# Second clip moved from VectorE to GpSimd, with two of the three stores, and the passed channels spread over fewer steps

**Profile.** How to read it: one execution, slowest core, us unless ns; L and a number is a source line. 1 busy time by engine, 2 the same in 40 slices (tenths; PEclk the granted TensorE clock), 3 DMA queues, 4 the chain that set the end, 5 groups by cost and what they waited for, 6 DMA issues and landing times. The chain is left out here.

```text
span 529.5 us, 6991 instructions
## 1 busy us (share of the span) xinstructions
PE 457.8 (86%) x2616; PEld 253.9 (48%) x2616; DVE 495.2 (94%) x390; ACT 423.9 (80%) x227; POOL 1.3 (0%) x9
## 2 busy tenths in 40 slices
PE   4997988898888888988888899888888988888680
PEld 2454544455545454545444555454544554444340
DVE  5657999999999999999999999999999999999974
ACT  2564989888888898888889988888898888886644
POOL 0000000000000000000000000000000000000000
PEclk9899999999999999999999999999999999999886
DMA  8999888999999999999999999999999999988774
GB/s 308 430 370 340 326 328 315 409 419 421 416 424 432 420 427 413 424 427 413 423 427 426 427 404 413 429 421 415 427 427 424 423 407 433 423 315 315 279 322 182
DMA packets 24424, 206.81 MB, mean 391 GB/s; under 512 B 3296, under 2 KB 3296, under 8 KB 12512
## 3 DMA queue, kind: packets, MB, share of 16 engines
q1 hardware_dynamic: 12352, 103.95, 49.7%
q10 hardware_dynamic: 12064, 102.77, 45.9%
HBM read 103.95 MB, written 102.76 MB: 390 GB/s over the span
## 5 line engine op out<-in xcount | busy, mean ns | idle before, releaser
L433 PE MATMUL conv<-packed,signs 128*128 128x392 f16 x2304 | 413.7, 335 | 54.3 <-DVE main L317 41.9
L433 PEld LDWEIGHTS conv<-packed,signs 128*128 128x128 f16 x2304 | 223.6, 98 | 234.0 <-issue 66.2
L568 ACT ACTIVATE main<-main,t 128x3136 f32<-128x3136 f32 (+1 forms) x34 | 93.7, 2755 | 60.1 <-DVE main L324 60.1
L317 DVE SCALAR_TENSOR_TENSOR main<-conv,t,main 128x1568 f32<-128x1568 f32 x64 | 118.1, 1846 | 7.0 <-PE conv L443 7.0
L324 DVE TENSOR_SCALAR main<-main,t 128x3136 f32<-128x3136 f32 (+1 forms) x66 | 122.7, 1859 | 0.3
L309 DVE SCALAR_TENSOR_TENSOR main<-low_conv,t,main 128x1568 f32<-128x1568 f16 x64 | 118.0, 1843 | 1.9 <-ACT low_conv L503 1.9
L503 ACT ACTIVATE low_conv<-conv 128x1568 f16<-128x1568 f32 x64 | 93.8, 1466 | 16.6 <-PE conv L433 12.4
L549 ACT ACTIVATE high<-main,t 128x3136 f32<-128x3136 f32 x32 | 92.7, 2897 | 12.3 <-DVE main L324 12.3
L302 DVE TENSOR_TENSOR packed<-upper,lower 128x1680 f16<-128x1680 f16 x64 | 66.0, 1031 | 8.1 <-PE conv L433 4.5
L513 ACT ACTIVATE upper<-main,t 128x1624 f16<-128x1624 f32 x31 | 51.1, 1648 | 7.4 <-DMA main<-x 5.4
L443 PE MATMUL conv<-low_conv,unpack 128*128 128x392 f16 x256 | 52.8, 328 | 3.7 <-ACT low_conv L503 3.7
(11 more groups left out here) (39 smaller groups left out, 9.7 us busy)
## 6 DMA issues: line engine op xcount, KB each, us to landing
main<-x SPq DMA_DIRECT2D x31, 1568.0 KB, 12.5
out<-main ACTq DMA_DIRECT2D x30, 1568.0 KB, 12.2
pass<-x SPq DMA_DIRECT2D x32, 784.0 KB, 15.3
main<-x SPq DMA_DIRECT2D x32, 784.0 KB, 8.0
out<-high ACTq DMA_DIRECT2D x32, 784.0 KB, 9.3
out<-pass ACTq DMA_DIRECT2D x32, 784.0 KB, 8.2
out<-main ACTq DMA_DIRECT2D x4, 784.0 KB, 3.3
main<-w SPq DMA_DIRECT2D x2, 576.0 KB, 8.4
```

The source lines that it names most:

```text
L317: nc.vector.scalar_tensor_tensor(out=x_up, in0=bank_view(buffers(k, n)[0]), scalar=gain[:, k:k + 1], in1=x_up, op0=ALU.mult, op1=ALU.add). ...
L433: ins = nc.tensor.matmul(conv[b][:, chunk * BANK:chunk * BANK + CHUNK], signs[k][:, tap * P:(tap + 1) * P], window[:, :, 0:SIDE], start=(t ...
L568: nc.scalar.activation(done, done, ACT.Identity, bias=clip_bias[:, 1:2]).then_inc(out_final, 1)
```

**Timings so far.**

| what | value |
|---|---|
| time, median of 3 runs | 530.99 us (530.37 to 531.41) |
| profiled execution, its own time | 531.57 us |
| its span | 529.5 us |
| busy: TensorE, VectorE, ScalarE, GpSimd | 457.8, 495.2, 423.9, 1.3 us |
| moved to and from HBM | 206.81 MB, mean 391 GB/s |

**Reference program.**

```python
def bconv3x3(x, w):                     # 3x3, padding 1
    return conv(binarize(x), binarize(w))       # binarize: +1 where x >= 0, else -1

x_act, x_idle = x[:, :128], x[:, 128:]
out = hardtanh(bn1(bconv3x3(x_act, w1)) + x_act)
x_idle = x_idle + move0_bias
out = channel_shuffle(concatenate([out, x_idle], axis=1))
x_act2, x_idle2 = out[:, :128], out[:, 128:]
out = hardtanh(bn2(bconv3x3(x_act2, w2)) + x_act2)
x_idle2 = x_idle2 + move1_bias
return channel_shuffle(concatenate([out, x_idle2], axis=1))
```

**Change tried.**

- The clip of the second result leaves VectorE. GpSimd does it in two halves, in place, for all images but the last two. The half of `sum_up` waits until `pack(1)` of the next step has ended, that of `sum_low` until `pack(0)` of the same step has ended; after each of these VectorE goes on with a sum whose first operand lies in PSUM.
- ScalarE adds the last bias and stores the main tile one step later (image c - 4 in place of c - 3).
- GpSimd issues the stores of the high and pass tiles; ScalarE keeps that of the main tile.
- In the loop six pass tiles are loaded, added to and stored in eight steps, in six slots. The rest are done in the last steps, two a step.
- At the start five main tiles are loaded ahead in place of six, and four pass tiles in place of two.

```diff
@@ -34,9 +34,11 @@
 HPIX = HROWS * SIDE
 MAIN_SLOTS = 8
 HIGH_SLOTS = 2
-PASS_SLOTS = 4
+PASS_SLOTS = 6
 AHEAD = 3
-AHEAD_AT_START = 6
+AHEAD_AT_START = 5
+PASS_AT_START = 4
+PASS_TURN = 6
 WARM_UP = 24
 WARM_GAP = 8
@@ -103,8 +105,20 @@
     return c % HIGH_SLOTS, it * (MAIN_SLOTS // HIGH_SLOTS) + c // HIGH_SLOTS
-def pass_slot(it, c):
-    return c % PASS_SLOTS, it * (MAIN_SLOTS // PASS_SLOTS) + c // PASS_SLOTS
+PASS_HEAD_LOADS = {c: (c + PASS_AT_START - 1,) for c in (1, 2, 3, 4)}
+PASS_LOADS = {5: (8,), 6: (9,), 7: (10,), 9: (11,), 10: (12,), 11: (13,)}
+PASS_LAST_LOADS = {5: (8, 9), 6: (10, 11), 7: (12, 13)}
+PASS_HEAD_ADDS = {1: (0, 1), 2: (2, 3), 3: (4, 5)}
+PASS_ADDS = {4: (6,), 5: (7,), 7: (8,), 8: (9,), 9: (10,), 11: (11,)}
+PASS_LAST_ADDS = {4: (6,), 5: (7,), 7: (8, 9), 8: (10, 11), 9: (12, 13)}
+def passes(it, c, head, turn, last):
+    table = turn if not isinstance(it, int) else last if it else head
+    return [(it * PASS_TURN + k, k % PASS_SLOTS, it + k // PASS_SLOTS) for k in table.get(c, ())]
 def binary_block(nc, x, w1, w2, params, out):
@@ -208,12 +224,11 @@
                 src = x[bass.ds(image(it, c), 1), 0:P, :].rearrange("o (a i) q -> (o i) a q", a=2)
                 sp.dma_start(main[slot][:, :], src).then_inc(act_in[slot], 16)
-            def load_pass(it, c, reused=True):
-                slot, turn = pass_slot(it, c)
+            def load_pass(n, slot, turn, reused=True):
                 if reused:
                     sp.wait_ge(pass_out[slot], turn * 16)
-                src = x[bass.ds(image(it, c), 1), P + HALF:2 * P, :].rearrange("o i (h q) -> (o i h) q", h=2)
+                src = x[bass.ds(n, 1), P + HALF:2 * P, :].rearrange("o i (h q) -> (o i h) q", h=2)
                 sp.dma_start(pass_tile[slot][:, :], src).then_inc(pass_in[slot], 16)
             def load_mix(it, c):
@@ -233,14 +248,16 @@
             sp.dma_start(raw_w[1], w2).then_inc(s_w[1], 16)
             for c in range(2, AHEAD_AT_START):
                 load_act(0, c, reused=False)
-                if c - 2 < PASS_SLOTS // 2:
-                    load_pass(0, c - 2, reused=False)
+                load_pass(c - 2, c - 2, 0, reused=False)
+            load_pass(PASS_AT_START - 1, PASS_AT_START - 1, 0, reused=False)
             for it, c in steps(sp.Fori, MAIN_SLOTS, head=MAIN_SLOTS - AHEAD, turns=3, count=IMAGES + 1):
                 peeled = isinstance(it, int) and it == 0
                 leaving = image(it, c - 1)
                 if leaving is not None:
                     load_mix(it, c - 1)
+                for n, slot, turn in passes(it, c, PASS_HEAD_LOADS, PASS_LOADS, PASS_LAST_LOADS):
+                    load_pass(n, slot, turn, reused=not peeled or n >= PASS_SLOTS)
                 ahead = c + AHEAD_AT_START - 1 if peeled and c < MAIN_SLOTS - AHEAD else c + AHEAD
                 if image(it, ahead) is not None and not (peeled and c == 0) and not (peeled and c < MAIN_SLOTS - AHEAD and ahead >= MAIN_SLOTS):
                     if peeled and ahead == MAIN_SLOTS - 1:
@@ -248,13 +265,11 @@
                         sp.wait_ge(s_signs[0], 1)
                         sp.wait_ge(s_signs[1], 1)
                     load_act(it, ahead, reused=not peeled or ahead >= MAIN_SLOTS)
-                if image(it, c + 1) is not None and not (peeled and c + 1 < PASS_SLOTS // 2):
-                    load_pass(it, c + 1, reused=not peeled or c + 1 >= PASS_SLOTS)
             for s in range(HIGH_SLOTS):
                 sp.wait_ge(high_out[s], 16 * (IMAGES // HIGH_SLOTS))
             for s in range(PASS_SLOTS):
-                sp.wait_ge(pass_out[s], 16 * (IMAGES // PASS_SLOTS))
+                sp.wait_ge(pass_out[s], 16 * len(range(s, IMAGES, PASS_SLOTS)))
             for s in range(MAIN_SLOTS):
                 sp.wait_ge(main_out[s], 16 * (IMAGES // MAIN_SLOTS + in_halves(IMAGES - MAIN_SLOTS + s)))
@@ -317,12 +332,12 @@
                 nc.vector.scalar_tensor_tensor(out=x_up, in0=bank_view(buffers(k, n)[0]), scalar=gain[:, k:k + 1], in1=x_up,
                                                op0=ALU.mult, op1=ALU.add).then_inc(up_summed[k], 1)
-            def clip(k, part, *sums):
+            def clip(k, part, *sums, signal=None):
                 for summed, n in sums:
                     dve.wait_ge(summed[k], n + 1)
                 nc.vector.tensor_scalar(part, part, high[:, k:k + 1], low[:, k:k + 1],
-                                        ALU.min, ALU.max).then_inc(clipped[k], 1)
+                                        ALU.min, ALU.max).then_inc(signal or clipped[k], 1)
             for k in (0, 1):
@@ -402,17 +417,15 @@
                     if in_halves(last):
                         sum_low(1, tile, last)
-                        clip(1, rows(tile, HROWS, HROWS), (low_summed, last))
+                        clip(1, rows(tile, HROWS, HROWS), (low_summed, last), signal=clipped_half)
                         sum_up(1, tile, last)
-                        clip(1, rows(tile, 0, HROWS), (up_summed, last))
+                        clip(1, rows(tile, 0, HROWS), (up_summed, last), signal=clipped_half)
                         continue
                     sum_up(1, tile, last)
                     sum_low(1, tile, last)
                 if ahead is not None:
                     scale_lower(ahead)
-                if last is not None:
-                    clip(1, tile[:, :], (low_summed, last), (up_summed, last))
                 if ahead is not None:
                     pack(0, ahead)
                 if now is not None:
@@ -550,34 +555,37 @@
                                          bias=high_add).then_inc(moved, 1)
                 if now is not None:
                     round_low(0, now, reused=not isinstance(now, int) or now > 0)
-                if leaving is not None:
-                    act_engine.wait_ge(moved, leaving + 1)
-                    store_high(leaving, high_slot(it, c - 1)[0])
-                    slot, turn = pass_slot(it, c - 1)
+                for n, slot, turn in passes(it, c, PASS_HEAD_ADDS, PASS_ADDS, PASS_LAST_ADDS):
                     act_engine.wait_ge(pass_in[slot], turn * 16 + 16)
                     nc.scalar.activation(pass_tile[slot][:, :], pass_tile[slot][:, :], ACT.Identity,
                                          bias=pass_add).then_inc(pass_added, 1)
-                if last is not None:
+                done = image(it, c - 4)
+                if done is not None and not in_halves(done):
+                    act_engine.wait_ge(clipped_low, done + 1)
+                    act_engine.wait_ge(clipped[1], done + 1)
+                    tile = main[main_slot(it, c - 4)[0]]
+                    nc.scalar.activation(tile[:, :], tile[:, :], ACT.Identity,
+                                         bias=clip_bias[:, 1:2]).then_inc(out_final, 1)
+                if in_halves(last):
+                    if last == IMAGES - 2:
+                        act_engine.wait_ge(out_final, ended(done))
+                        store_out(done, main_slot(it, c - 4)[0], 0, SIDE)
                     tile = main[main_slot(it, c - 3)[0]]
-                    parts = (rows(tile, HROWS, HROWS), rows(tile, 0, HROWS)) if in_halves(last) else (tile[:, :],)
-                    for part, done in enumerate(parts):
+                    for part, half in enumerate((rows(tile, HROWS, HROWS), rows(tile, 0, HROWS))):
                         if part == 1 and is_last(before):
                             round_low(1, before, reused=True)
-                        act_engine.wait_ge(clipped[1], ended(last, part))
-                        nc.scalar.activation(done, done, ACT.Identity,
+                        act_engine.wait_ge(clipped_half, ended(last, part) - (IMAGES - 2))
+                        nc.scalar.activation(half, half, ACT.Identity,
                                              bias=clip_bias[:, 1:2]).then_inc(out_final, 1)
-                        if in_halves(last):
-                            act_engine.wait_ge(out_final, ended(last, part))
-                            store_out(last, main_slot(it, c - 3)[0], (1 - part) * HROWS, HROWS)
+                        act_engine.wait_ge(out_final, ended(last, part))
+                        store_out(last, main_slot(it, c - 3)[0], (1 - part) * HROWS, HROWS)
                 if before is not None and not is_last(before):
                     round_low(1, before, reused=last is not None)
-                if leaving is not None:
-                    act_engine.wait_ge(pass_added, leaving + 1)
-                    store_pass(leaving, pass_slot(it, c - 1)[0])
-                if last is not None and not in_halves(last):
-                    act_engine.wait_ge(out_final, ended(last))
-                    store_out(last, main_slot(it, c - 3)[0], 0, SIDE)
+                if done is not None and not in_halves(done) and not in_halves(last):
+                    act_engine.wait_ge(out_final, ended(done))
```

(34 more changed lines are left out.)

**Estimate beforehand.** VectorE, full at 15.2 us a step, was to give way to the transfers at 14.4 us, above TensorE's 13.8. 531 - 19 (loop) - 7 (first five images) + 2 (drain and added ScalarE work) = 507 us, range 494 to 526.

**After the run.** Change in run time: -0.47%.

The changed kernel takes 529.09 us (median of 20 runs, 524.42 to 538.29), the kernel before 530.81 us in the same sessions (527.63 to 533.95). The ratio is 0.9953, 95% interval 0.9931 to 0.9976: half a per cent faster, where 4.5% was forecast. The ratio leaves out three slow runs of the changed kernel (533.9 to 538.3 us).

What follows compares the result with a forecast made beforehand.

Steps and rivals of the forecast that it cites:

- The step that failed: In the loop: with VectorE down to 13.3 us, TensorE (13.8 us) and above it the transfers limit the step, 14.4 us.
- The start: First five images, transfers not full (324 GB/s at 60 to 90 us): the step can fall to TensorE's 13.8 us, saving 7 us.
- Transfers as the next limit: In the loop: 6.06 MB an image at the measured 421 GB/s gives a step of 14.4 us.
- GpSimd's clips hide: Each half clip starts beside a PSUM sum of 1.85 us; about 1 us a step is free for any excess.
- The slot that comes free a step later: Main tile's store leaves one step later, so its slot's reload comes closer to when it is wanted: some tenths a step.
- The drain: After the loop: six tiles put off, 9.6 MB, meet room for 9.0 MB; the rest and added ScalarE work cost some 2 us.
- -19 in the loop: 24 steps in the loop save 0.8 us each, 19 us.

**Why the prediction was wrong.**

**Main cause.** The change took 1.9 us a step off VectorE, but a ring of waits with almost the same length stood right behind it: first clip on VectorE, copy to the high tile on ScalarE (2.9 us), load of the mixed channels into the rows just copied (8.2 us to land), threshold on VectorE in the next step, next first clip. In the changed kernel 16 of 24 rounds waited for that load and took 15.4 us on average, seven others took 14.0 to 14.5 us, and the average step fell only from 15.22 to 15.02 us. With the copy and the load cut in two parts that overlap, and nothing else changed, the kernel took 510.4 us in place of 529.1, at a step of 14.37 us; the same cut in the kernel before the change took it to 528.4 from 530.8 us.

**The step that failed.** The prediction said that with VectorE relieved the next limits were TensorE and, above it, the transfers, and gave the step 14.4 us. It looked for the next limit among busy times and never added up the chain of waits from one step to the next. Before the change the load was issued at 211.29 us and wanted at 220.11, 8.8 us later, while its median landing was 8.0 us: 0.8 us of room. The hoped-for step, shorter by 0.8 us, used it up, and in the rounds that waited the load took 7.5 to 9.6 us, 8.85 on average. Why it took longer there than the median before is open. This is a term missing from the sum, worth 0.65 us on each of 24 steps (15.02 - 14.37).

**The start: missed too, and only in part explained.** The prediction took 7 us off ahead of the loop. The clip of image 6 came at 115.3 us, no earlier than before (114.7). With the cut it came at 111.4 us; but the cut brought it from 114.7 to 112.0 us in the kernel before as well, so only 1.2 of these 3.9 us hang on the change, and why the start did not come nearer to the forecast is open.

**Transfers as the next limit: not reached, and not shown.** The prediction's 6.06 MB an image at 421 GB/s gave a step of 14.4 us. With the ring cut the step was 14.37 us at 418 GB/s, as forecast. That does not show that the transfers set it: most of its rounds took 14.02 to 14.46 us without a wait for a load, about as long as the rounds of the changed kernel that did not wait, and VectorE waited 11.0 us for TensorE between 90 and 440 us, against 4.0 us for this load. In the changed kernel the rate was only 393 GB/s between 200 and 321.6 us; that was a result of the long steps and not their cause, since the same bytes in the same queues ran at 418 GB/s once the ring was cut. Who reads the busy share of the DMA engines alone, 0.99 in the one and 1.01 in the other, sees no difference.

**GpSimd's clips hide: right but for five.** The prediction wanted each half clip inside the PSUM sum beside it. A half clip takes 1.66 us and that sum 1.85 us. But GpSimd also issues stores, and in five of 64 cases a store, with the wait ahead of it, put a clip off until it fell beside the sum of the lower half, which reads SBUF alone and then took 2.08 to 3.55 us in place of 1.84. That is 4 us in the whole kernel, and it went away when ScalarE issued the stores. The Trainium skill, page GPSIMD Engine Reference, section 3.1, gives 1.03 cycles an element for short one-input bodies, which at 1.2 GHz is an estimate of 1.35 us for 1568 elements; the trace's 1.66 us is what counts.

**The slot that comes free a step later: seen, but without a price.** The prediction gave it some tenths a step. SyncE did wait 58.2 us for stores between 90 and 440 us. With the store issued 2.4 us sooner the wait fell to 37.6 us and the kernel took 531.8 us, no faster; in the 510.4 us kernel the wait was 69.5 us. A reload three steps ahead can bear it here.

**The drain: about right.** The work after the loop took 3.4 us longer than before (52.8 against 49.4 us from the clip of image 30), forecast 2.

**Sum.** Forecast -19 in the loop, -7 at the start, +2 in the drain; the traces show -4.8, +0.6 and +3.4 us.

**What to carry to other kernels.**

When the fullest engine is relieved, the next limit need not be the next fullest one. Follow one datum from a step to the same place in the next step, add durations and landings, and compare with the step you hope for; a wait that is absent today with 0.8 us of room is there tomorrow. When a DMA load stands in such a ring, cut copy and load into parts so that the consumer of the first part can start; moving the load to another queue made the kernel slower here (543.2 us). And an engine that both issues transfers and computes can be late with its computing: look at the longest instances of what it must hide behind, not only at their mean.

**What was not expected of the hardware.**

- VectorE's packing (two float16 SBUF inputs) took 2.85 us in place of 1.03 when a GpSimd clip of 1.64 us fell on it. With the clips gated to start beside PSUM sums, it kept its 1034 ns. A sum with both inputs in SBUF took up to 3.55 us in place of 1.84 beside such a clip, and the sum with one input in PSUM kept its 1.85 us. The Trainium skill, page SBUF — State Buffer, section Who interferes with whom, says that a VectorE instruction with two SBUF inputs contends with a GpSimd instruction that reads SBUF, and one with at most one SBUF input outside the two-port modes does not. By both halves of that, the trace agrees.
- The load of the mixed channels goes to 64 partitions, every second one. Where almost nothing but its packets moved, the rate fell to about half (busy time of the kernel after, 212 to 215 us):

```profile
212.00:215.00 3.00, 3.00 (x20) 1.71 (x18) 2.53 (x4) 3.00 (x2) 1.06 (x2) 1.00 0.93 230
```

In these 3 us 53 packets of 12,544 bytes of this load began; they take 467 to 1465 ns, 823 on average, where the median of all packets of this size between 90 and 440 us is 469 ns. The share of 0.93 hides it. In slices of 1 us between 90 and 440 us, 36 of the changed kernel's were below 300 GB/s, 5 of the kernel before's and 3 of those of the kernel with the cut. No run isolates the cause.
